# Early-fusion block on one core: first loads on two queues, the first slot written out, Newton steps at other places

### Which function is being tuned?

```python
t = _unfold3x3(x)                                   # nine taps, d = 9*64
h1 = jax.nn.relu(einsum('bld,dc->blc', t, W1) + b1)
s  = jax.nn.sigmoid(einsum('blc,cd->bld', h1, W2) + b2)
h  = einsum('bld,dc->blc', t * s, W3) + b3
h  = concatenate([h, txt], axis=1)
WK = jnp.linalg.pinv(W_Q)                           # 64 x 64, by Newton steps in the kernel
h  = h + attention(layernorm(h))                    # q = x W_Q, k = x WK.T, v = x W_V.T
h  = h + top2_of_8_experts(layernorm(h))
```

### What was edited?

The loads ahead of slot 0 are issued from SP and from ACT in turn. `conv(0)` waits for the first three weight chunks and the two main windows, and in its middle for the rest. The biases of the expert layer come later, under a semaphore of their own. Slot 0 is written out by itself, with `conv(1)` after its second `gate_in`, with the bound's pieces between its other work, and with one Newton step in place of three; step k of slot i is now `3 * (i - 1) + 1 + k`, so that slot 7 has three steps where it had one. In slots 1 to 7 `refine` and `residual` stand at other places on PE and on DVE, and the token statistics move there too.

```diff
@@ -121,6 +121,11 @@
 GATE_AT = gate_plan()
+
+
+def step_of(i, k):
+
+    return NSTEP * (i - 1) + 1 + k
 def rho_schedule():
...
@@ -442,8 +447,6 @@
             w1_in = tok_w1.rearrange("p (k c) -> p k c", c=128)
             w1_at = w1_sb.rearrange("p (k c) -> p k c", c=C)
-            sp.dma_start(w1_at[0:C, 0:3], w1_in[0:C, 0:3, 0:C]).then_inc(s["d_w1"], 16)
-            sp.dma_start(w1_at[C:128, 0:3], w1_in[C:128, 3:6, 0:C]).then_inc(s["d_w1"], 16)
             def load_xa(i, side):
                 r, b = i // 2, i % 2 * 2 + side
@@ -456,29 +459,16 @@
                 sp.dma_start(xc[i % XBUF][side][0:C], pair[b][C:128, at:at + STEP]).then_inc(d_x[i % XBUF], 16)
                 sp.dma_start(xc[i % XBUF][side][C:128], pair[b][C:128, at + 1:at + 1 + STEP]).then_inc(d_x[i % XBUF], 16)
-            load_xa(0, 0)
-            load_xa(0, 1)
-            sp.dma_start(w1_at[0:C, 3:5], w1_in[0:C, 6:9:2, 0:C]).then_inc(s["d_w1"], 16)
-            sp.dma_start(w1_at[C:128, 3], w1_in[C:128, 7, 0:C]).then_inc(s["d_w1"], 16)
+            sp.dma_start(w1_at[0:C, 0:3], w1_in[0:C, 0:3, 0:C]).then_inc(s["d_w1"], 16)
+            sp.dma_start(xa[0][0], pair[0][:, PW:PW + XW]).then_inc(s["d_first"], 16)
+            sp.dma_start(w1_at[0:C, 3:5], w1_in[0:C, 6:9:2, 0:C]).then_inc(s["d_w1b"], 16)
             load_xc(0, 0)
-            load_xc(0, 1)
-            sp.dma_start(b1_sb, tok_b1).then_inc(s["d_tokw"], 16)
-            sp.dma_start(w2_sb, tok_w2).then_inc(s["d_tokw"], 16)
-            sp.dma_start(b2_sb, tok_b2).then_inc(s["d_tokw"], 16)
-            sp.dma_start(w3_sb[:, :], tok_w3).then_inc(s["d_tokw"], 16)
-            sp.dma_start(small_sb[:, :], small).then_inc(s["d_small"], 16)
-            for side in range(2):
-                sp.dma_start(b3_col[side * C:(side + 1) * C], tok_b3[0:1, :].rearrange("o c -> c o")).then_inc(s["d_tokw"], 16)
-            sp.dma_start(a_in, wq).then_inc(s["d_pin"], 16)
-            sp.dma_start(a_tt, wq_t).then_inc(s["d_pin"], 16)
-            sp.dma_start(wv_sb, wv).then_inc(s["d_pin"], 16)
-            sp.dma_start(wo_sb, wo_t).then_inc(s["d_pin"], 16)
-            sp.dma_start(eb1_sb, ffn_b1).then_inc(s["d_tokw"], 16)
-            sp.dma_start(gb_sb, gate_b).then_inc(s["d_tokw"], 16)
             for i in range(1, XBUF):
                 for side in range(2):
                     load_xa(i, side)
                     load_xc(i, side)
+            sp.dma_start(eb1_sb, ffn_b1).then_inc(s["d_ebias"], 16)
+            sp.dma_start(gb_sb, gate_b).then_inc(s["d_ebias"], 16)
             sp.wait_ge(s["z_text"], 1)
             for b in range(B):
@@ -584,10 +574,16 @@
         def _(pe):
             def conv(i):
-                pe.wait_ge(d_x[i % XBUF], 96 * (i // XBUF + 1))
                 if i >= 1:
+                    pe.wait_ge(d_x[i % XBUF], 96 * (i // XBUF + 1) - (0 if i % XBUF else 32))
                     pe.wait_ge(s["h1_relu"], i)
+                else:
+                    pe.wait_ge(s["d_w1"], 32)
+                    pe.wait_ge(s["d_first"], 32)
                 for k in range(CHUNKS):
+                    if i == 0 and k == 3:
+                        pe.wait_ge(s["d_w1b"], 32)
+                        pe.wait_ge(d_x[0], 64)
                     for side in range(2):
                         rows = 128 if k < CHUNKS - 1 else C
                         src = window(xc[i % XBUF][side], 0, 128, 0) if k == 3 else \
@@ -597,7 +593,6 @@
                 mm.then_inc(s["h1_ps"], 1)
-            pe.wait_ge(s["d_w1"], 64)
             conv(0)
@@ -605,11 +600,17 @@
             pe.wait_ge(s["d_small"], 16)
             pe.matmul(ps[0:C, 7, 192:256], wv_sb[:, 0:C], wo_sb, start=True, stop=True)
             pe.matmul(ps[0:C, 7, 0:C], a_t, a_t, start=True, stop=True).then_inc(s["p_init"], 1)
-            pe.wait_ge(s["p_chain"], 1)
-            pe.transpose(ps[0:1, 7, 64:128], rowsum, ident[0:C, 0:C]).then_inc(s["p_init"], 1)
-            pe.wait_ge(s["p_chain"], 2)
-            pe.matmul(ps[0:C, 7, 128:129], sm("ones", 1)[:, 0:C], rowmax[0:1, :], start=True, stop=True)\
-              .then_inc(s["p_init"], 1)
+
+            def largest_row():
+
+                pe.wait_ge(s["p_chain"], 1)
+                pe.transpose(ps[0:1, 7, 64:128], rowsum, ident[0:C, 0:C]).then_inc(s["p_init"], 1)
+
+            def spread_bound():
+
+                pe.wait_ge(s["p_chain"], 2)
+                pe.matmul(ps[0:C, 7, 128:129], sm("ones", 1)[:, 0:C], rowmax[0:1, :], start=True, stop=True)\
+                  .then_inc(s["p_init"], 1)
             def gate_in(i, k):
@@ -681,28 +682,41 @@
                     pe.matmul(ps[:, 7, 128:192], xtx, resid, start=True, stop=True)
                     pe.matmul(ps[0:C, 7, 64:128], resid, xt, start=True, stop=True).then_inc(s["xn_ps"], 1)
-            pe.wait_ge(s["d_tokw"], 128)
-            for i in range(PAIRS):
-                residual(NSTEP * i)
+            pe.wait_ge(s["d_w2"], 16)
+            gate_in(0, 0)
+            gate_in(0, 1)
+            largest_row()
+            conv(1)
+            spread_bound()
+            gate_in(0, 2)
+            residual(0)
+            gate_in(0, 3)
+            gate_in(0, 4)
+            refine(0)
+            pe.wait_ge(s["d_tokw"], 48)
+            taps_out(0, 0)
+            taps_out(0, 1)
+            for i in range(1, PAIRS):
+                residual(step_of(i, 0))
                 gate_in(i, 0)
                 gate_in(i, 1)
                 rounds_at(i, 0)
-                refine(NSTEP * i)
+                refine(step_of(i, 0))
                 if i >= 1:
                     for k in range(2, CHUNKS):
                         taps_out(i - 1, k)
                 rounds_at(i, 1)
-                residual(NSTEP * i + 1)
+                residual(step_of(i, 1))
                 gate_in(i, 2)
-                refine(NSTEP * i + 1)
                 gate_in(i, 3)
                 rounds_at(i, 2)
-                residual(NSTEP * i + 2)
+                refine(step_of(i, 1))
                 if i + 1 < PAIRS:
                     conv(i + 1)
+                residual(step_of(i, 2))
                 rounds_at(i, 3)
-                refine(NSTEP * i + 2)
                 gate_in(i, 4)
+                refine(step_of(i, 2))
                 if i >= 1:
                     turn(i - 1)
                 taps_out(i, 0)
@@ -983,10 +997,34 @@
                     round_out_of(ROUND_AT[i, place])
-            act.wait_ge(s["d_tokw"], 128)
+            w1_in = tok_w1.rearrange("p (k c) -> p k c", c=128)
+            w1_at = w1_sb.rearrange("p (k c) -> p k c", c=C)
+            act.dma_start(w1_at[C:128, 0:3], w1_in[C:128, 3:6, 0:C]).then_inc(s["d_w1"], 16)
+            act.dma_start(xa[0][1], pair[1][:, PW:PW + XW]).then_inc(s["d_first"], 16)
+            act.dma_start(w1_at[C:128, 3], w1_in[C:128, 7, 0:C]).then_inc(s["d_w1b"], 16)
+            act.dma_start(xc[0][1][0:C], pair[1][C:128, 2 * PW:2 * PW + STEP]).then_inc(d_x[0], 16)
+            act.dma_start(xc[0][1][C:128], pair[1][C:128, 2 * PW + 1:2 * PW + 1 + STEP]).then_inc(d_x[0], 16)
+            act.dma_start(b1_sb, tok_b1).then_inc(s["d_b12"], 16)
+            act.dma_start(w2_sb, tok_w2).then_inc(s["d_w2"], 16)
+            act.dma_start(b2_sb, tok_b2).then_inc(s["d_b12"], 16)
+            act.dma_start(a_in, wq).then_inc(s["d_pin"], 16)
+            act.dma_start(a_tt, wq_t).then_inc(s["d_pin"], 16)
+            act.dma_start(wv_sb, wv).then_inc(s["d_pin"], 16)
+            act.dma_start(wo_sb, wo_t).then_inc(s["d_pin"], 16)
+            act.dma_start(small_sb[:, :], small).then_inc(s["d_small"], 16)
+            act.dma_start(w3_sb[:, :], tok_w3).then_inc(s["d_tokw"], 16)
+            for side in range(2):
+                act.dma_start(b3_col[side * C:(side + 1) * C], tok_b3[0:1, :].rearrange("o c -> c o")).then_inc(s["d_tokw"], 16)
+            act.wait_ge(s["d_b12"], 32)
             act.activation(tiny, b1_sb, ACT.Sigmoid)
             hidden_layer(0)
-            for i in range(PAIRS):
+            sigmoids(0, 0)
+            sigmoids(0, 1)
+            hidden_layer(1)
+            for k in range(2, CHUNKS):
+                sigmoids(0, k)
+            act.wait_ge(s["d_tokw"], 48)
+            for i in range(1, PAIRS):
                 sigmoids(i, 0)
                 sigmoids(i, 1)
                 rounds_at(i, 0)
@@ -1125,6 +1163,7 @@
                 act.activation(y_t[m % 2], ps[:, 4 + m % 2, 0:UN], ACT.Copy).then_inc(s["e_yt"], 1)
             act.wait_ge(s["y_out"], TT)
+            act.wait_ge(s["d_ebias"], 32)
             for u in range(NU):
                 copy_x(u)
                 if u == 6:
@@ -1169,20 +1208,6 @@
         @block.vector
         def _(dve):
-            dve.wait_ge(s["p_init"], 1)
-            dve.tensor_copy(vo_sb, ps[0:C, 7, 192:256]).then_inc(s["w_vo"], 1)
-            dve.tensor_reduce(rowsum, ps[0:C, 7, 0:C], AX.X, ALU.add, apply_absolute_value=True)\
-               .then_inc(s["p_chain"], 1)
-            dve.wait_ge(s["p_init"], 2)
```

(58 more changed lines are left out.)

### What does the profiler show before the change?

One profiled execution on the slowest core, in us unless ns is written; L12 is line 12 of the kernel. 1 busy time (PEld: TensorE's weight loads), 2 busy tenths in 40 slices (PEclk: granted clock), 3 DMA queues, 4 the chain that ended last, 5 costly groups with the idle time before them and its releaser, 6 DMA issues.

```text
span 689.0 us, 9708 instructions
## 1 busy us (share of the span) xinstructions
PE 598.8 (87%) x3457; PEld 325.5 (47%) x3457; DVE 449.2 (65%) x1104; ACT 357.4 (52%) x826; POOL 39.5 (6%) x63
## 2 busy tenths in 40 slices
PE   4899999999999856795078749899999999999997
PEld 1444444444444423334045349755555555555554
DVE  0445665567777799665799957678655566655663
ACT  1244444457777746922244433465555666556663
POOL 0000000000000000000177600000000000000000
PEclk9799999999999975995555555599999999999999
DMA  5422422232220002000000004166666676666660
GB/s 148 105 63 64 169 62 66 75 111 64 63 63 1 0 1 79 1 0 5 19 11 1 0 1 149 76 222 229 227 227 232 233 260 234 244 244 243 242 237 21
DMA packets 30396, 77.46 MB, mean 112 GB/s; under 512 B 18331, under 2 KB 22200, under 8 KB 26488
## 3 DMA queue, kind: packets, MB, share of 16 engines
q1 hardware_dynamic: 30347, 76.83, 32.6%
HBM read 73.09 MB, written 3.74 MB: 111 GB/s over the span
## 4 chain that ended last, share of the span: by engine, by line
PE 73%; DVE 20%; ACT 3%; issue 2%; SPq 1%; DMA 0%; DVEq 0%; ACTq 0%
PE ps L868 14%; PE ps L879 14%; PE ps L595 9%; PE ps L632 8%; PE ps L623 7%; PE ps L892 4%; PE ps L757 3%; PE ps L889 3%; DVE work L1497 2%; PE ps L661 2%; DVE work L1480 2%; DVE work L1211 2%; PE ps L844 2%; DVE work L1486 1%; DVE work L1491 1%
## 5 line engine op out<-in xcount | busy, mean ns | idle before, releaser
L1119 ACT ACTIVATE vx<-ps,bias 128x448 f32<-128x448 f32 x232 | 127.9, 634 | 95.5 <-PE ps L868 95.5
L1612 DVE TENSOR_TENSOR vx<-vx 128x448 f32<-128x448 f32 x232 | 132.4, 621 | 63.6 <-ACT vx L1119 61.5
L1211 DVE TENSOR_TENSOR work<-work,vx 128x448 f32<-128x448 f32 x140 | 79.9, 620 | 49.9 <-ACT work L941 49.7
L868 PE MATMUL ps<-stack_f,wts_f 64*128 64x224 f32 x928 | 105.6, 367 | 1.4 <-DVE work L1517 0.8
L941 ACT ACTIVATE work<-ps,bias 128x448 f32<-128x448 f32 x140 | 78.9, 636 | 48.2 <-PE ps L623 48.2
L879 PE MATMUL ps<-vx 128*64 128x448 f32 x464 | 100.4, 552 | 0.0
L868 PEld LDWEIGHTS ps<-stack_f,wts_f 64*128 64x128 f32 x928 | 75.5, 187 | 33.3 <-ACT vx L1119 21.3
L623 PE MATMUL ps<-wts_f 64*128 64x448 f32 x280 | 70.5, 579 | 0.0
L595 PE MATMUL ps<-vx,wts_f 128*64 128x448 f32 x280 | 61.9, 581 | 9.4 <-DMA vx<-in_pair_dram 9.4
L632 PE MATMUL ps<-work,w_sb 128*64 128x448 f32 x280 | 58.6, 549 | 0.0
L879 PEld LDWEIGHTS ps<-vx 128*64 128x64 f32 x464 | 28.3, 136 | 43.0 <-issue 42.6
(11 more groups left out here) (221 smaller groups left out, 773.0 us busy)
## 6 DMA issues: line engine op xcount, KB each, us to landing
vx<-cw_rows SPq DMA_DIRECT2D x29, 1792.0 KB, 7.3
vx<-in_pair_dram SPq DMA_DIRECT2D x28, 291.0 KB, 3.3
vx<-in_pair_dram SPq DMA_DIRECT2D x56, 116.0 KB, 3.5
out_dram<-h SPq DMA_DIRECT2D x28, 112.0 KB
work<-in_table_dram SPq DMA_DIRECT2D x1, 1780.0 KB, 9.1
work<-in_table_dram SPq DMA_DIRECT2D x1, 839.0 KB, 4.3
cw_rows<-stack_f SPq DMA_DIRECT2D x7, 56.0 KB, 2.0
wts_f<-in_tok_w_dram SPq DMA_DIRECT2D x1, 320.0 KB, 2.9
```

Of the source, the lines that this page charges most:

```text
L868: mm = pe.matmul(ps[:, q, 0:UN].rearrange("p (n s c) -> p n s c", s=2, c=TP)[:, :, side], ew1_c[rows, e * HID:(e + 1) * HID], all_t[rows, ...
L1119: act.activation(act_g[e], ps[:, e % 4, 0:UN], ACT.Gelu, bias=eb1_sb[:, e:e + 1]).then_inc(s["e_g"], 1)
L1211: ins = dve.tensor_tensor(u3, u3, src, ALU.mult)
L1612: dve.tensor_tensor(g4, g4, cw_b[m % 2][:, :, e], ALU.mult).then_inc(s["e_gm"], 1)
```

### How fast was the old version?

| what | before |
|---|---|
| median of 3 runs | 690.6 us (689.64 to 691.37) |
| profiled execution | 690.81 us, span 689.0 us |
| PE busy, share of the span | 598.8 us, 87% |
| DVE, ACT busy | 449.2 us, 357.4 us |
| share of the chain that ended last | PE 73%, DVE 20%, ACT 3% |
| first `conv` starts | 9.39 us |
| slot 1's first `gate_in` starts | 37.33 us |

### Faster or slower?

Change in run time: -1.6%.

The changed kernel takes 678.5 us (median of 4, 677.92 to 680.18) against 690.1 us (median of 4, 688.8 to 691.37), a ratio of 0.9836 with a 95% interval of 0.9809 to 0.9862: 11.6 us faster. The span of the profiled execution went from 689.0 to 678.3 us, 10.7 us less; the profiled execution of the changed kernel is the slowest of its four (680.18 us).

What follows compares the result with a forecast made beforehand. The prediction took PE to bound the first layer, with early savings reaching the end. Its terms, 9.8 + 4.7 - 1.4, gave about 13 us saved and a forecast of 677.5 us, range 673 to 684 us.

Steps and rivals of the forecast that it cites:

- PE as the bound in the first layer: First layer: once the first convolution starts, the chain of waits is almost all PE.
- All of the gain passing through to the end: Later layers can only start after the first layer, so what the first slots save reaches the end.
- The first convolution at about 6.5 us: Kernel start: with two queues and ACT's table loaded first, the first convolution starts at about 6.5 instead of 9.39 us.
- The first gate matmul at about 14 us: After the first ReLU: the first gate matmul starts at about 14 instead of 18.52 us, no longer waiting for the bound.
- 9.8 us saved ahead of slot 1: Front of the kernel: slot 1 is reached at about 27.5 instead of 37.33 us, 9.8 us saved.
- 4.7 us from the idle time in the slots: Six three-step slots: PE's 0.78 us wait for DVE's refine goes in each, 4.7 us saved.
- 1.4 us for two steps put off to slot 7: Slot 7: the two steps put off there cost PE about 0.7 us each, 1.4 us in all.
- The way to the other side: PE loses full clock for one slot and a half: some 17 us lost, about 694 us; chance of slower 0.03.

### Why the total was right and two of its terms were not

**Main cause.** The time fell because the refine and residual steps of the Newton iteration were put at other places in each slot of the first layer, on PE and on DVE. With that alone the kernel before took 678.1 us against 690.0; with everything else of the change but not that, it took 689.3. Before, PE waited 0.78 us in each of slots 1 to 6 for a refine on DVE that stood behind sigmoids and gate products; after, the chain of a slot is PE work without a gap, 15.05 us instead of 16.44.

**PE as the bound in the first layer: right. All of the gain passing through to the end: nearly.** In the two traces 11.63 us were won at the last convolution's ReLU (226.19 to 214.56 us) and 10.7 at the end. About 1.3 us went between 223 and 236 us, where the granted clock fell to 0.83 and 0.74 and 12 matmuls that had taken 0.91 and 0.92 us took 1.63 and 1.71. The medians differ by 11.6 us, and the profiled execution was the slowest of its four, so the other executions need not have lost this. Why the clock fell there is open.

**The first convolution at about 6.5 us: right.** It started at 6.29 us, though for a partly other reason: ACT issued its loads from 0.74 us on and loaded its table behind them, at 11.10 us; I had put the table first. The heavier traffic took back part of it: ACT's window, issued at 1.54 us, needed 4.6 us to land, not 3.6.

**The first gate matmul at about 14 us, since it no longer waits for the bound: wrong.** It started at 18.36 us, against 18.52 before. I removed the wait for the bound and overlooked the one ahead of it: PE's program still waits for the small tables before two little matmuls that come first. They landed at 17.64 us, 8.89 us after their issue, and PE was idle 5.43 us. The step that failed is that I took 3.6 us from issue to landing, read from one queue that issues a load every 0.6 us, as holding for two. With two queues SP's large windows took 6.6 us. The Trainium skill, page "DMA: Bandwidth & Descriptors", section "Issuing engines are not separate DMA queues", says that loads started by different engines run on the same 16 DMA engines and interleave, so that a second issuer saves only the time of issuing. The traces agree: the same 4.36 MB moved within the first 30 us in both kernels, and from 10 to 20 us the DMA engines were busy 0.95 of the time at 237 GB/s, where before it was 0.65 at 171. With the tables issued right behind slot 0's windows instead, PE waited 2.18 us for a weight matrix and 1.81 us for W2, and the kernel took 677.2 us, only 1.3 less.

**9.8 us saved ahead of slot 1: mis-sized, 4.64 us measured.** Of the 5.2 us that are missing, 4.4 are the wait above and 0.8 came behind it (14.3 us from the first gate matmul to slot 1, 13.5 forecast). What was gained is the written-out slot 0's, which brings the second convolution forward and has one Newton step for three, and not the loads'. With the old loads under the changed kernel 4.19 of the 4.64 us stayed, and the kernel took 679.8 us. With the loads alone it took 693.7, 3.7 us more than before, as slot 0 began 2.3 us later and ran at a granted clock of 0.50. The new places would have won about as much there: with them alone, in slot 0 too, the ReLU behind the second convolution came 4.5 us earlier. The written-out slot 0 was not run by itself.

**4.7 us from the idle time in the slots: mis-sized, 8.45 us measured.** The mechanism was right, the term too small. I counted the 0.78 us in which PE was idle. A slot lost 1.39 us. The rest is the cost of small matmuls between large ones: with only the third step moved on PE, the slot took 15.33 us, with the second refine also behind both gate pairs 15.05. That is 1.11 and 0.28 us; of the 1.11, 0.78 are the idle time and 0.33 the rest. Most of that rest stands beside the convolution, where the residual's matmuls ahead of it took 0.43 us and the refine's first two behind it 0.36, and the small ones in their places now take 0.25 each.

**1.4 us for two steps put off to slot 7: right.** From the ReLU behind `conv(7)` to that behind `conv(9)` it took 29.97 us before and 31.42 after, 1.45 us more.

So the total was held by luck, by two errors of opposite sign: 5.2 us too much at the front and 3.8 us too little in the slots (13.1 forecast, 11.6 found). The way to the other side, a lost clock for a slot and a half, didn't come about: the granted clock was 1.00 from 30 to 220 us. Its price was a little high, as a matmul of the convolution took 0.20 us at full clock (20 in 4.06 us) and not 0.19.

### What carries over to other kernels?

When a small serial chain is threaded through a stream of large matmuls, put large work between each half-step and the one that needs it, on both engines, and keep groups of equal matmuls whole: the idle time that a profile shows (0.78 us) was only a little over half of what the places cost (1.39 us). Before a wait is called gone, read the program from that wait back to the engine's last work, as another wait may stand right behind it. A second DMA queue made the first loads land earlier and the later ones later, so look up what PE needs next before adding one. Here it cost 3.7 us with the old first slot, and with the written-out one it brought 1.3 us by the medians, which isn't clear of the noise.

### What did the runs show that I had not expected?

- A 307.5 KB load took 8.9 us from issue to landing with two queues full, and 3.7 us with one queue that issues a load every 0.6 us.
- The first convolution, the same 20 matmuls, took 6.70, 6.93, 5.56 and 6.16 us in four kernels with the old loads, and 6.04, 5.72, 6.30 and 5.70 us in four with the new ones. Differences of about 1 us at the start of a single trace are therefore not evidence of an edit.
- A gap of PE alone doesn't tell the clock behind it. With the loads alone PE was idle 5.80 us, then busy only 7.72 us of 20 to 30 us; the granted clock was 0.50 there, and the next convolution took 4.92 us. In the changed kernel it was idle 5.43 us, then busy 9.92 us of the same stretch, at a clock of 0.81. With the Newton steps at their new places alone the clock was 0.90 there, and the convolution took 4.13 us. What share of the front's gain is the clock and what is waiting, the runs don't separate.
- The changed kernel's trace lost 1.3 us to a lower clock from 226 to 234 us, behind an idle time of 2.2 us that stands in the kernel before as well, at a clock of 1.00. In the kernel with the tables issued earlier the stretch took 11.69 us, as before, and in the one with the steps put back 12.97.
